# A four-layer graph network on one core: VectorE's one-hot comparisons and head weighting with an operand in PSUM, and placing's target-lane matrices on ScalarE

### Which function is being tuned?

```python
# layer 0 (edge pass)
msg = silu(h[src] + (edge_attr @ we.T + be)); agg = segment_sum(msg, dst)
out = graph_norm(silu((1 + eps) * h + agg) + x)
# layer 1 (placing, second pass)
e = leaky_relu(h[row] @ a_src + h[col] @ a_dst + a_b)
attention = softmax(e, axis=0)            # over all edges
out = segment_sum(attention * h[col], row)
# layer 2 (heads): 8 heads of 16
score = clip(sum(K[src] * Q[dst]) / 4, -5, 5)
out = segment_sum(V[src] * softmax_over_dst(score), dst)
# layer 3 (relation)
rel = mlp([x[src], x[dst], edge_attr]); agg = segment_sum(rel, dst)
out = mlp([x, agg])
```

### Which lines change?

Four stages get `lane` in PSUM, written by a product with the identity, as the edge pass and heads had already for `oh`; banks are shared to make room. In placing, `is_rel` moves from VectorE (one comparison) to ScalarE (|x - lane|, then relu(1 - that)), with one buffer for each distance instead of two. In heads, ScalarE computes the exponential twice, to PSUM for the weighting and to the message's columns. In relation, two comparisons become one.

```diff
 phase_place
-        is_rel, is_lo, away = (... for n in range(3))
+        is_rel, is_lo = (... for n in range(2))
+        rel_away, lo_away = (wide[:, 2 * U * P + n * G8 * P:2 * U * P + (n + 1) * G8 * P] for n in range(2))
+        lane = k.psum[:, 7, 0:P]
+        expand_bank = lambda j, h: 4 + h * (1 + j)
 TensorE
+                pe.matmul(lane, k.ident[:], k.lane[:], start=True, stop=True).then_inc(lane_set, 1)
                 def score(i, j):
-                    pe.wait_ge(rel_used, n + 1 + PER)
+                    pe.wait_ge(rel_ready, n + 1)
                 def expand(i, j):
-                        pe.wait_ge(rows_ready, 2 * n + h + 1)
+                        pe.wait_ge(rows_ready, 2 * n + 3 - h)
-                            mm = pe.matmul(k.psum[:, 4 + 2 * j + h, ...
+                            mm = pe.matmul(k.psum[:, expand_bank(j, h), ...
 ScalarE
+                def distances(i, j):
+                    n = PER * i + j
                     a.wait_ge(lo_in[j], 16 * i + 16)
+                    a.wait_ge(lo_ready, n + PER)
+                    nc.scalar.activation(lo_away, lo[:, j, :], ACT.Abs, bias=k.minus_part[:, 0:1]).then_inc(lo_used, 1)
+                    a.wait_ge(rel_in[j], 16 * i + 16)
+                    if not (isinstance(n, int) and n < 1):
+                        a.wait_ge(rel_ready, n)
+                    nc.scalar.activation(rel_away, rel[:, j, :], ACT.Abs, bias=k.minus_part[:, 0:1]).then_inc(rel_used, 1)
+                def are_nought(i, j):
+                    n = PER * i + j
+                    a.wait_ge(scored, n + 1)
+                    a.wait_ge(lo_used, n + 1 + PER)
+                    nc.scalar.activation(is_lo[:, j, :], lo_away, ACT.Relu, bias=k.ones[:, 0:1], scale=-1.0).then_inc(lo_ready, 1)
+                    if not (isinstance(n, int) and n < PER):
+                        a.wait_ge(expanded, 2 * (n - PER) + 2)
+                    a.wait_ge(rel_used, n + 1 + PER)
+                    nc.scalar.activation(is_rel[:, j, :], rel_away, ACT.Relu, bias=k.ones[:, 0:1], scale=-1.0).then_inc(rel_ready, 1)
 VectorE
-                def matrices(i, j):
-                    v.wait_ge(rel_in[j], 16 * i + 16)
-                    v.wait_ge(rows_ready, 2 * (PER * i + j) + 2)
-                    v.tensor_scalar(is_rel[:, j, :], rel[:, j, :], k.part[:, 0:1], None, ALU.is_equal).then_inc(rel_used, 1)
-                    v.tensor_tensor(mask[:, j, :, 0:NT], k.lane[:, 0:NT]...
+                    v.tensor_tensor(mask[:, j, :, 0:NT], lane[:, 0:NT]...
 phase_attend
-                    v.tensor_tensor(oh[:, g], k.lane[:]...
+                    v.tensor_tensor(oh[:, g], lane...
 phase_heads
+        share = k.psum[:, 6, 0:G * HEADS].rearrange("p (q h) -> p q h", q=G)
                 def sum_into_nodes(i, j):
+                    pe.wait_ge(kept, n + 3)
                 def weigh(i, j):
+                    a.wait_ge(msg_ready, n + GROUPS)
+                    nc.scalar.activation(share, score[:, j % 2], ACT.Exp).then_inc(weighed, 1)
                     a.wait_ge(spread, n + 1)
-                    nc.scalar.activation(msg[:, j % 2, :, D:D + HEADS], score[:, j % 2], ACT.Exp).then_inc(weighed, 1)
+                    nc.scalar.activation(msg[:, j % 2, :, D:D + HEADS], score[:, j % 2], ACT.Exp).then_inc(kept, 1)
                 def sum_of_head(i, j):
+                    v.wait_ge(kept, n + 1)
                 def messages(i, j):
+                    v.wait_ge(spread, GROUPS * i + j + 1)
-                                    msg[:, j % 2, :, D:D + HEADS].unsqueeze(3).to_broadcast([P, G, HEADS, HD]),
+                                    share.unsqueeze(3).to_broadcast([P, G, HEADS, HD]),
 phase_relation
-        sums = lambda j, q: k.psum[:, 4 + 2 * (j % 2) + q // 2, ...
+        sums = lambda j, q: k.psum[:, 4 + (q // 2) * (1 + j % 2), ...
                 def sum_into_nodes(i, j):
-                    pe.wait_ge(added, G * n + G)
+                    pe.wait_ge(added, G * n + G + 2)
                 def sum_matrix(i, j):
-                    for h in range(2):
-                        ins = v.tensor_tensor(oh[:, j % 2, 2 * h:2 * h + 2], k.lane[:]...
-                    ins.then_inc(oh_ready, 1)
+                    v.tensor_tensor(oh[:, j % 2], lane.unsqueeze(1).to_broadcast([P, G, P]), ...
+                                    ALU.is_equal).then_inc(oh_ready, 1)
```

More of the change, by code:

```diff
@@ L879, in phase_place @@
         turned_x = wide[:, 0:NT * P].rearrange("p (t e) -> p t e", e=P)
-        is_rel, is_lo, away = (wide[:, n * U * P:(n + 1) * U * P].rearrange("p (j e) -> p j e", j=PER) for n in range(3))
+        is_rel, is_lo = (wide[:, n * U * P:(n + 1) * U * P].rearrange("p (j e) -> p j e", j=PER) for n in range(2))
+        rel_away, lo_away = (wide[:, 2 * U * P + n * G8 * P:2 * U * P + (n + 1) * G8 * P] for n in range(2))
         wide = wide[:, 3 * U * P:]
@@ L895, in phase_place @@
                              "place_read", "rows_ready", "slot_free"))
-        src_known = sem("src_known")
+        src_known, rel_ready, lane_set = sem("src_known"), sem("rel_ready"), sem("lane_set")
+        lane = k.psum[:, 7, 0:P]
+        expand_bank = lambda j, h: 4 + h * (1 + j)
         chain, ready, preset, bias_in, sp_turn, pool_turn = (
@@ L970, in expand @@
                     for h in range(2):
-                        pe.wait_ge(rows_ready, 2 * n + h + 1)
+                        pe.wait_ge(rows_ready, 2 * n + 3 - h)
                         for q in range(G * h, G * h + G):
-                            mm = pe.matmul(k.psum[:, 4 + 2 * j + h, (q % G) * D:(q % G + 1) * D],
+                            mm = pe.matmul(k.psum[:, expand_bank(j, h), (q % G) * D:(q % G + 1) * D],
                                            is_rel[:, j, q * P:(q + 1) * P], H[:, bass.ds(regs["node"][G8 * j + q], 1), 0:D],
@@ L993, in _ @@
                 a.wait_ge(linear.product, linear.count)
-                def distance(i, j):
+                def distances(i, j):
+                    n = PER * i + j
                     a.wait_ge(lo_in[j], 16 * i + 16)
[L996 to L1002, removed]
+                    a.wait_ge(lo_ready, n + PER)
[13 more added lines that the diff above has]
+                    nc.scalar.activation(is_rel[:, j, :], rel_away, ACT.Relu, bias=k.ones[:, 0:1], scale=-1.0).then_inc(rel_ready, 1)
                 def copy(i, j):
@@ L1012, in copy @@
                         nc.scalar.copy(rows[:, G8 * j + G * h:G8 * j + G * h + G, 0:D],
-                                       k.psum[:, 4 + 2 * j + h, :].rearrange("p (q d) -> p q d", d=D)).then_inc(rows_ready, 1)
-                pipeline(a, ITERS, PER, distance, is_nought, copy, lags=(0, 0, 1), loads=PER + 1)
+                                       k.psum[:, expand_bank(j, h), :].rearrange("p (q d) -> p q d", d=D)).then_inc(rows_ready, 1)
+                pipeline(a, ITERS, PER, distances, are_nought, copy, lags=(0, 0, 1), loads=PER + 1)
             @block.vector
@@ L1080, in _ @@
                 v.wait_ge(bias_in, 16)
-                def matrices(i, j):
-                    v.wait_ge(rel_in[j], 16 * i + 16)
-                    v.wait_ge(rows_ready, 2 * (PER * i + j) + 2)
-                    v.tensor_scalar(is_rel[:, j, :], rel[:, j, :], k.part[:, 0:1], None, ALU.is_equal).then_inc(rel_used, 1)
+                v.wait_ge(lane_set, 1)
                 def make_mask(i, j):
@@ L1089, in make_mask @@
                     v.wait_ge(placed_done, n + 1)
-                    v.tensor_tensor(mask[:, j, :, 0:NT], k.lane[:, 0:NT].unsqueeze(1).to_broadcast([P, G8, NT]),
+                    v.tensor_tensor(mask[:, j, :, 0:NT], lane[:, 0:NT].unsqueeze(1).to_broadcast([P, G8, NT]),
                                     k.hi_cols[:, eight(i, j)].unsqueeze(2).to_broadcast([P, G8, NT]),
@@ L1137, in penalty @@
                     v.tensor_tensor(rows[:, at, D], part[:, 3, at], pen[:, eight(i, j)], ALU.add).then_inc(ready, 1)
-                pipeline(v, ITERS, PER, make_mask, matrices, pick_place, pick_score, sum_place, sum_score, source, bias, where,
-                         leak, penalty, lags=(0, 0, 1, 1, 1, 1, 1, 1, 1, 1, 1))
+                pipeline(v, ITERS, PER, make_mask, pick_place, pick_score, sum_place, sum_score, source, bias, where,
+                         leak, penalty, lags=(0, 1, 1, 1, 1, 1, 1, 1, 1, 1))
                 v.wait_ge(ready, PER * ITERS)
@@ L1182, in phase_attend @@
         e = scores[:, 0:STEPS]
+        lane, lane_set = k.psum[:, 5, 0:P], sem("lane_set")
         sums = lambda g, h: k.psum[:, g % BANKS:g % BANKS + 1, h * D:(h + 1) * D]
@@ L1263, in one_hot @@
                     v.wait_ge(product, SLOTS * i + g + 1)
-                    v.tensor_tensor(oh[:, g], k.lane[:].unsqueeze(1).to_broadcast([P, G, P]),
+                    v.tensor_tensor(oh[:, g], lane.unsqueeze(1).to_broadcast([P, G, P]),
                                     ring[:, g * G:g * G + G, D + 1:D + 2].to_broadcast([P, G, P]),
@@ L1311, in phase_heads @@
```

(16 more changed lines are left out.)

### What does the profiler show before the change?

The page is one execution under the profiler, slowest core; times in us unless marked ns, Lnnn a source line. Parts: engine busy times, 40 slices in busy tenths (PEclk is TensorE's granted clock), DMA queues, the critical chain, the costliest instruction groups (busy, mean ns, idle before and its releaser), DMA issues. The chain is left out here.

```text
span 6466.9 us, 91046 instructions
## 1 busy us (share of the span) xinstructions
PE 4087.9 (63%) x19915; PEld 3577.4 (55%) x19916; DVE 3012.8 (47%) x8069; ACT 1619.7 (25%) x2757; POOL 3393.4 (52%) x3536
## 2 busy tenths in 40 slices
PE   4444444456877787868754444444458888888887
PEld 3444444446767776766643334333346766666665
DVE  5444444465323332327754554545564444444445
ACT  0111111113222222226532222222223333333332
POOL 3556555533565656565435555555525555555551
PEclk6666667765555555559976766767679999899899
DMA  4323222244222222227633333333324444444441
GB/s 100 82 82 84 79 80 81 82 75 97 79 80 79 80 81 81 79 66 195 168 103 95 95 93 97 94 94 97 94 96 125 131 128 135 125 129 129 127 127 49
DMA packets 491155, 645.53 MB, mean 100 GB/s; under 512 B 94519, under 2 KB 354059, under 8 KB 490798
## 3 DMA queue, kind: packets, MB, share of 16 engines
q1 hardware_dynamic: 346462, 312.02, 17.8%
q0 software_dynamic: 132032, 325.99, 17.5%
q10 hardware_dynamic: 12560, 6.52, 0.7%
HBM read 554.38 MB, written 89.82 MB: 100 GB/s over the span
## 5 line engine op out<-in xcount | busy, mean ns | idle before, releaser
L1550 POOL DMA_INDIRECT R<-table_ps,r_idx x832 | 807.2, 970 | 768.4 <-DVE r_idx L1624 439.3
L1334 POOL DMA_INDIRECT R<-table_kv,h_idx x832 | 803.7, 966 | 710.8 <-DVE h_idx L1406 395.7
L1157 POOL DMA_INDIRECT by_src<-R,p_idx x832 | 824.6, 991 | 645.0 <-issue 243.3
L626 POOL DMA_INDIRECT R<-table,c_idx x784 | 748.1, 954 | 556.7 <-issue 261.0
L1363 PE MATMUL psum<-R,h_oh 128*128 128x137 f32 x1664 | 347.7, 370 | 814.7 <-DVE R L1473 764.5
L658 PE MATMUL psum<-R,c_oh 128*128 x1664 | 362.1, 385 | 669.4 <-remote 197.2
L1363 PEld LDWEIGHTS psum<-R,h_oh 128*128 128x128 f32 x1664 | 304.7, 264 | 845.4 <-DVE R L1473 780.7
L1572 PE MATMUL psum<-w_L_gnn_re_w,r_ea 128*128 128x256 f32 x1664 | 557.7, 419 | 238.4 <-DVE X L1662 221.4
L658 PEld LDWEIGHTS psum<-R,c_oh 128*128 128x128 f32 x1664 | 309.4, 278 | 720.0 <-issue 720.0
L1683 DVE TENSOR_TENSOR R<-R,psum 128x256 f32 x832 | 347.2, 417 | 770.2 <-remote 382.0
L973 PE MATMUL psum<-R 128*128 x1664 | 433.6, 425 | 204.5 <-issue 202.2
(11 more groups left out here) (334 smaller groups left out, 7441.6 us busy)
## 6 DMA issues: line engine op xcount, KB each, us to landing
R<-by_src SPq DMA_DIRECT2D x220, 260.0 KB, 3.1
r_ea<-in_ea_t SPq DMA_DIRECT2D x832, 64.0 KB
R<-in_ea_t SPq DMA_DIRECT2D x196, 256.0 KB
R<-rel_rows SPq DMA_DIRECT2D x104, 256.0 KB
R<-lo_rows SPq DMA_DIRECT2D x104, 256.0 KB
h_rel<-rel_rows SPq DMA_DIRECT2D x208, 128.0 KB
r_rel<-rel_rows SPq DMA_DIRECT2D x208, 128.0 KB
by_src<-R,p_idx POOLq DMA_INDIRECT x832
```

The source lines that it names most:

```text
L626: g.indirect_dma_start(out=rows[:, u, :], out_offset=None, in_=table, in_offset=bass.IndirectOffsetOnAxis(ap=idx[:, j // GROUPS % 2, u:u + ...
L1157: g.indirect_dma_start(out=by_src, out_offset=bass.IndirectOffsetOnAxis(ap=idx[:, u:u + 1], axis=0), in_=rows[:, u, :], in_offset=None).th ...
L1334: g.indirect_dma_start(out=rows[:, u, :], out_offset=None, in_=table, in_offset=bass.IndirectOffsetOnAxis(ap=idx[:, u:u + 1], axis=0)).the ...
L1550: g.indirect_dma_start(out=rows[:, u, :], out_offset=None, in_=table, in_offset=bass.IndirectOffsetOnAxis(ap=idx[:, u:u + 1], axis=0)).the ...
```

### How fast was the old version?

| | value |
|---|---|
| time, median of three | 6465.2 us |
| profiled execution | 6468.74 us, span 6466.9 us |
| busy: PE, PEld, DVE, ACT, POOL | 4087.9, 3577.4, 3012.8, 1619.7, 3393.4 us |
| GpSimd in heads: one indirect gather (L1334) | 966 ns, x832 |
| VectorE in heads: weighting from SBUF alone (L1454) | 688 ns, x208 |
| VectorE in heads: comparison with an operand in PSUM (L1431) | 688 ns, x208 |
| VectorE in placing: target-lane matrices (L1085) | 756 ns, x104 |
| VectorE in placing: mask (L1090) | 578 ns, x104 |
| mean granted TensorE clock | 0.732 of full speed |

### What did the forecast say?

No single engine was taken as full in placing, the second pass, heads and relation; GpSimd's bursts of indirect transfers set the time. Gains of 20 + 7 + 10 = 37 us from 6465 gave 6428 us, range 6350 to 6510.

### Did it help?

The kernel now needs 2.3% more time.

The changed kernel takes 6609.63 us, the median of eight runs (6589.41 to 6631.81), against 6465.12 us for the kernel before: a ratio of 1.0228, with a 95% interval of 1.0207 to 1.0249. It is 144 us slower.

What follows compares the result with a forecast made beforehand.

Steps and rivals of the forecast that it cites:

- a gain of 10 us: Relation: one comparison replacing two saves 31 us of VectorE time, perhaps a third on the path, 10 us.
- indirect transfers get cheaper once VectorE's operations have an operand in PSUM: Placing and relation: transfers of 991 and 970 ns approach the edge pass's 954 ns, winning at most 31 and 13 us.
- about half of the time saved on transfers in placing and relation is on the path, 20 us: Placing and relation: about half the transfer savings lies in bursts that set the time, counted as 20 us.
- the second pass's comparison falls from 720 to about 690 ns: Second pass: 220 comparisons each save 30 ns, 7 us, as VectorE is nearly full there.
- relation's 2 x 420 ns to about 690: Relation: two comparisons of 420 ns become one of about 690 ns, saving 208 x 150 ns of VectorE time.
- ScalarE's two more operations in placing hide: Placing: 239 us of added ScalarE work, made a group ahead of the products, should hide.
- its slower case: Placing: products wait for ScalarE's chain, a third of 239 us on the path, giving 6508 us; slower 0.23.
- heads' second exponential hides: Heads: ScalarE's second exponential should hide and win nothing.

### Why was the prediction wrong?

The kernel got 2.3% slower (6609.63 us against 6465.12), where 6428 us was forecast. The main cause is a wait in relation. To make room for the lane constant in PSUM, two groups share a bank for their first two sums, so TensorE's sum products must wait until VectorE has made two of the four additions of the group before. With nothing but that wait moved, in the kernel before and with its banks as they were, the time rose to 6564.97 us from 6463.86, a ratio of 1.0167 (1.0134 to 1.0201), and TensorE waited 309.2 us for those additions, where it had waited for none. In exchange it waited only 10.5 us ahead of the hidden products (the first layer of relation's MLP), 238.4 us before; the net loss is what VectorE shows, 99 us more idle time before its additions, in a stage 97 us longer.

- *That the forecast looked at durations, and at one engine's added work, but at no added wait.* This is the step that failed. The sum held relation only as a gain of 10 us, from fewer and shorter comparisons, and put the price of its shared bank at nothing without saying so. The change raises one wait by two additions there; the prediction does not name it. VectorE works through relation in bursts with pauses of some 7 us between. Before, TensorE used the pause to make the sums ahead. With the later wait it ends the pause with them still to make, at a granted clock of 0.55 in one such place against 1.00 in full work, and VectorE and then GpSimd's next burst wait behind them: after one pause in the changed kernel eight sum products took 3.02 us, and VectorE waited 1.50 us for them. With relation put back in the changed kernel, the ratio fell to 1.0102 (1.005 to 1.0153), so the stage is worth about 1.25% of the 2.28%.
- *That indirect transfers get cheaper once VectorE's operations have an operand in PSUM.* The durations fell: 991 to 968 ns in placing, 966 to 945 in heads, 970 to 945 in relation, or 17 to 21 us of GpSimd's time per stage. The cause given is borne out in heads, where the changed stage alone had 945 ns and the old stage with only its new wait 969. In placing a comparison also left VectorE, and nothing tells the two apart. In relation most of the fall has another cause: with nothing but the later wait, and the comparisons still reading SBUF alone, a transfer cost 951 ns. What the operand in PSUM took away there is the tail, a longest transfer of 1206 ns with the wait alone and 958 in the changed kernel. The Trainium skill, "SBUF — State Buffer", section "SBUF: two separate sides", has VectorE with two SBUF inputs and a GpSimd operation that reads SBUF exclude each other. The trace of relation before the change agrees: a transfer, which takes its index from SBUF, took 1.17 us beside such comparisons, and others in the same burst 0.94 us.
- *That about half of the time saved on transfers in placing and relation is on the path, 20 us.* Not borne out where it could be seen alone: with only placing changed the ratio is 1.0023 (0.9998 to 1.0048), no gain from 17 us less transfer time. GpSimd was idle for hundreds of microseconds in each stage, and its idle time in placing rose from 645.0 to 680.0 us as its busy time fell. In relation, the wait alone costs 1.67% and the whole stage's change 1.25%; the difference may be what the shorter operations give back, but the intervals are 0.7 and 1% wide.
- *That the second pass's comparison falls from 720 to about 690 ns, and relation's 2 x 420 ns to about 690.* Right: 685 and 684 ns. For the second pass 7 us were expected; the stretch from placing's last transfer to heads' first was 382 us in both profiles with the new comparison and 392 to 398 us in the six with the old, so about that and a little more was won. Relation's 10 us are lost in its wait and cannot be seen.
- *That ScalarE's two more operations in placing hide.* Nearly right. 239 us were expected; the two added operations measure 118.6 and 118.4 us. (ScalarE's busy time in placing rose only from 343 to 541 us, as neighbouring operations overlap by about 0.1 us in the trace.) Placing alone moved the kernel by 0.23%, with an interval that just reaches nothing (0.9998 to 1.0048), so a cost of up to about 0.5% is not excluded. The forecast had its slower case here, at 6508 us; the loss came from other stages and went further.
- *That heads' second exponential hides.* The step missed the wait that comes with it. Changing heads alone cost 0.69% (1.0045 to 1.0094). Giving the old kernel only the wait that a single buffer forces, so that ScalarE's exponential comes after the weighting of the group before, cost 0.45% (1.0017 to 1.0073).

Why VectorE pauses for some 7 us in relation at all, in the old kernel too, stays open. The trace puts 382.0 of its 770.2 us of idle time before the additions down to something outside the core's engines in the old kernel, and 724.5 of 892.0 us in the changed one; no run here took the pauses away.

### What carries over to other kernels?

When a change asks for a bank, look at what gives it up: which wait has to come earlier or later, and which engine used the slack. The Trainium skill, "PSUM — Partial Sum Buffer", section "PSUM bank collisions raise a hardware error", wants accesses of two engines ordered by bank, not by address; that is why two groups in one bank need the stricter wait even for different columns. In this kernel the price was not the shared bank but the lost run-ahead (1.0168 with both, 1.0167 with the wait alone, each within some 0.4% either way), in a stage where another engine works in bursts. The time that one engine waits newly is not the price either: here 309.2 us of new waiting replaced 238.4 us of old, and the stage grew by 97 us. A wait can be priced before anything is built on it: put the stricter wait alone into the old kernel, which stays ordered, and time it.

### What did the runs show of the hardware?

- With VectorE's operand in PSUM the transfers lost a tail and did not shift: the median stayed 946 ns in heads and relation, while the longest fell from 1512 to 1017 ns and from 1207 to 958 ns.
- A mean can fall for another reason: with relation's wait alone moved, transfers went from 970 to 951 ns with the longest still at 1206 ns; 40 of the 832 took over 1.0 us where 90 had. Presumably the bursts of VectorE and GpSimd meet less often; no run tested that.
- Products that come first after a pause cost more than their count says. Eight sum products took 3.02 us after one in the changed kernel and 1.89 us elsewhere. In the kernel with the wait alone eight took 3.57 us where the granted clock was 0.55, after a pause, and 1.89 us where it was 1.00. Moving another kind of product to the front moves this cost with it: the hidden products fell from 419 to 398 ns as the sum products rose from 390 to 451.
- Some of VectorE's pauses in relation end about 2 us after GpSimd's last transfer of a burst: at 5416.30 us with the last transfer over at 5414.73 in the changed kernel, and at 5431.70 us with it over at 5429.63 in the kernel before. Others do not: in the kernel before one ended at 5416.02 us, before that burst's last transfer began at 5416.85. So the one does not simply wait for the other; no run tested it.
